# Weights and ternary blocks turned by DMA transposes in place of TensorE transposes

**Trace summary.** One profiled execution on the slowest core, in us unless ns is written; L12 is line 12 of the kernel. 1 busy time (PEld: TensorE's weight loads), 2 busy tenths in 40 slices (PEclk: granted clock), 3 DMA queues, 4 the chain that ended last, 5 costly groups with the idle time before them and its releaser, 6 DMA issues.

```text
span 1388.1 us, 29043 instructions
## 1 busy us (share of the span) xinstructions
PE 1264.1 (91%) x11394; PEld 732.2 (53%) x11502; DVE 879.8 (63%) x2053; ACT 583.4 (42%) x1165; POOL 385.6 (28%) x328
## 2 busy tenths in 40 slices
PE   6878899999999999999988979998998998799998
PEld 3346677788544444444454554444445555565553
DVE  6869999988432222004667784869895666666751
ACT  3547899999432222220323252422222423242520
POOL 3001100000243233221142110533430089994300
PEclk9989999999999999999999989999999997789999
DMA  7214453210254236752113110443440001110001
GB/s 218 80 55 122 124 169 112 83 53 26 62 124 102 76 91 145 221 134 76 46 18 92 33 47 0 124 105 89 117 121 1 0 33 60 58 39 1 1 24 38
DMA packets 73926, 108.30 MB, mean 78 GB/s; under 512 B 14920, under 2 KB 31816, under 8 KB 73800
## 3 DMA queue, kind: packets, MB, share of 16 engines
q1 hardware_dynamic: 49288, 74.73, 17.2%
q0 software_dynamic: 18816, 23.07, 9.4%
q10 hardware_dynamic: 5696, 8.76, 2.0%
HBM read 121.22 MB, written 2.10 MB: 89 GB/s over the span
## 4 chain that ended last, share of the span: by engine, by line
PE 67%; DVE 24%; issue 4%; ACT 3%; DMA 2%; DVEq 0%; SPq 0%; ACTq 0%
PE psum L675 41%; PE psum L1027 7%; PE psum L1351 4%; PE psum L684 3%; PE psum L913 2%; DVE stats L2150 2%; DVE big L2366 2%; DVE big L2360 2%; PE psum L1039 1%; DMA ybuf<-in_ctx_dram 1%; PE psum L888 1%; PE psum L690 1%; DVE big L2118 1%; PE psum L1339 1%; PE psum L906 1%
## 5 line engine op out<-in xcount | busy, mean ns | idle before, releaser
L675 PE MATMUL psum<-y_mem,ring_hi 128*128 128x512 bf16 x867 | 265.1, 385 | 11.6 <-DVE y_mem L2088 4.1
L3146 POOL TENSOR_TENSOR ring_lo<-stage,ring_hi 128x512 bf16<-128x512 f32 x128 | 152.0, 1212 | 192.5 <-DMA ring_hi<-in_L_xattn_Wff_dram 76.3
L675 PE MATMUL psum<-ring_hi,y_mem 128*128 128x512 bf16 x551 | 165.1, 385 | 5.9 <-DVE ring_lo L2703 3.3
L675 PE MATMUL psum<-y_mem,ring_lo 128*128 128x512 bf16 x440 | 169.5, 385 | 0.3
L675 PEld LDWEIGHTS psum<-y_mem,ring_hi 128*128 (+1 forms) x896 | 87.2, 99 | 112.2 <-issue 9.2
L1473 ACT ACTIVATE big<-psum 100x512 bf16<-100x512 f32 (+3 forms) x208 | 109.7, 560 | 26.4 <-PE psum L684 20.3
L675 PE MATMUL psum<-ring_lo,y_mem 128*128 128x512 bf16 x347 | 115.3, 384 | 3.6 <-issue 1.7
L3141 POOL DMA_DIRECT2D ring_hi<-in_L_xattn_Wff_dram x12 | 9.6, 799 | 347.0 <-DVE big L2385 307.2
L2474 DVE TENSOR_TENSOR side<-psum,ybuf 128x512 f32<-128x512 f32 x32 | 22.1, 692 | 117.0 <-ACT ybuf L1718 117.0
L675 PEld LDWEIGHTS psum<-ring_hi,y_mem 128*128 128x128 bf16 x576 | 56.8, 99 | 72.1 <-issue 7.9
L2366 DVE TENSOR_TENSOR big<-psum,big 100x512 bf16<-100x512 f32 x128 | 87.0, 680 | 9.0 <-ACT big L1473 8.4
(11 more groups left out here) (291 smaller groups left out, 2801.3 us busy)
## 6 DMA issues: line engine op xcount, KB each, us to landing
big<-in_ctx_dram SPq DMA_DIRECT2D x64, 200.0 KB
stage<-in_L_xattn_Wff_dram SPq DMA_DIRECT2D x12, 1024.0 KB, 5.3
ybuf<-in_ctx_dram SPq DMA_DIRECT2D x50, 200.0 KB
ring_hi<-in_L_xattn_Wff_dram POOLq DMA_DIRECT2D x12, 512.0 KB, 7.4
ybuf<-in_L_ffn_W_fc_dram ACTq DMA_DIRECT2D x16, 256.0 KB, 3.7
ybuf<-in_L_ffn_W_proj_dram ACTq DMA_DIRECT2D x16, 256.0 KB, 4.2
stage<-in_L_ffn_W_fc_dram SPq DMA_DIRECT2D x4, 1024.0 KB, 5.1
stage<-in_L_ffn_W_proj_dram SPq DMA_DIRECT2D x4, 1024.0 KB, 5.4
```

The source lines that it names most:

```text
L675: ins = pe.matmul(bank, l, r, start=n == 0, stop=n == len(passes) - 1)
L3146: ins = pool.tensor_tensor(lo[:, k], src[:, k], hi[:, k], ALU.subtract)
```

**Starting point.**

| what | value |
|---|---|
| time, median of 3 runs (lowest to highest) | 1397.01 us (1394.51 to 1399.2) |
| span of the profiled execution | 1388.1 us |
| TensorE matmul busy | 1264.1 us, 91% |
| VectorE busy | 879.8 us, 63% |
| ScalarE busy | 583.4 us, 42% |
| GpSimd busy | 385.6 us, 28% |
| DMA, mean over the span | 78 GB/s |
| chain that ended last | PE 67%, DVE 24%, issue 4%, ACT 3%, DMA 2% |

**Computes.**

```python
r = sigmoid(einsum('btc,dc->btd', xr, W_r))          # L0 ffn: W_r, W_k, W_v
k = einsum('btc,dc->btd', xk, W_k)
out = r * einsum('btc,dc->btd', square(relu(k)), W_v)
...
return context @ Wout.T * gain                        # L1 xattn: Wout
...
qkv = x @ W_qkv.T + b_qkv                             # L1 attn: W_q, W_k, W_v
return out @ W_out.T + b_out                          # and W_out
...
h = einsum('btd,hd->bth', x, absmean(W_fc))           # L1 ffn: entries -1, 0, 1
h = layernorm(gelu(h), ln_w, ln_b)
return einsum('bth,dh->btd', h, absmean(W_proj))
```

**Change tried.** Entries of the kind "x" (three mixing weights, Wout, and the four weights of the second attention) no longer go into the ring by GpSimd. Their high part is loaded into `ybuf` (one buffer for all), the low part is written in quarters over `spare` and over the parts of the staging buffer that have been read, and the sync engine turns both into the ring with eight DMA transposes of 128x512. A ternary block is written over its own staging buffer and turned by four. The sync engine waits for each turn before it loads the next weight but one into that staging buffer; GpSimd waits for it before it loads the next high part. The slot of the ring is waited for by the sync engine ahead of the turn and not by GpSimd ahead of the load. `turn_weight` and `turn_ternary` leave TensorE, ScalarE and VectorE.

```diff
-            entry(("mixn", n), "n", rows(a["L0_ffn_W_" + n]))
+            entry(("mixn", n), "x", rows(a["L0_ffn_W_" + n]))
...
-            entry(("w1n", "o"), "n", rows(a["L1_attn_W_out"]))
+            entry(("w1n", "o"), "x", rows(a["L1_attn_W_out"]))
...
+        def raw_of(e):
+
+            return stage[:, e % STAGED].rearrange("p k n -> p (k n)").bitcast(BF16).rearrange("p (c n) -> p c n", n=D)
+
+        turn_hi = ybuf.rearrange("p i n -> p (i n)").bitcast(BF16).rearrange("p (k n) -> p k n", k=KC)
+
+        def turn_lo(e):
+
+            return (spare[:].bitcast(BF16), raw_of(e)[:, 0], raw_of(e)[:, 1], raw_of(e)[:, 2])
...
-            def turn_weight(w, h):
-                wait_split(pe, w)
-                for x, part in enumerate(w_of(w)):
-                    for z in range(2):
-                        key = "turn", w, x, z
-                        bank = open_bank(key, h).bitcast(BF16).rearrange("p (c n) -> p c n", c=2)
-                        for c2 in range(2):
-                            for c in range(KC):
-                                ins = pe.transpose(bank[:, c2, c * P:(c + 1) * P],
-                                                   part[:, c, (2 * z + c2) * P:(2 * z + c2 + 1) * P], identb[:])
-                        ins.then_inc(ready_of(key), 1)
-                    yield
-
             def wait_turned(w):
-                for x in range(2):
-                    for z in range(2):
-                        evacuated(pe, ("turn", w, x, z))
+                pe.wait_ge(weight_turned, turned_by[w])
...
-                for t in range(4, 8):
-                    for z in range(2):
-                        evacuated(pe, ("tt", t, z))
+                wait_turned(TERNARY[7])
...
-            rest = itertools.chain(blend(norms("mix", 0), itertools.chain(fold(0, 0), turn_weight(("mixn", "r"), 1), turn_weight(("mixn", "k"), 1))),
-                                   turn_y("mix", 0), turn_weight(("mixn", "v"), 0), mixing(0), gate(0), squares(0))
+            rest = itertools.chain(blend(norms("mix", 0), fold(0, 0)), turn_y("mix", 0), mixing(0), gate(0), squares(0))
...
-            def turn_weight(w, h):
-                for x, part in enumerate(w_of(w)):
-                    key = "turn", w, x, 0
-                    bank = produced(act, key)
-                    produced(act, ("turn", w, x, 1))
-                    act.activation(part[:, 0:2, :], bank.bitcast(BF16).rearrange("p (c n) -> p c n", c=2), ACT.Copy)\
-                        .then_inc(freed_of(key), 1)
-                    yield
...
+            def turn_block(e):
+                sp.wait_ge(pool_split, e + 1)
+                key = key_of[e]
+                if entries[e][0] == "x":
+                    wait_slot(sp, e)
+                    for k in range(KC):
+                        sl = slice(k * P, (k + 1) * P)
+                        sp.dma_start_transpose(w_of(key)[0][:, :, sl], turn_hi[:, k]).then_inc(weight_turned, 16)
+                        sp.dma_start_transpose(w_of(key)[1][:, :, sl], turn_lo(e)[k]).then_inc(weight_turned, 16)
+                else:
+                    t = e - W["fc", 0]
+                    if t % 2 == 0:
+                        wait_slot(sp, e)
+                    for k in range(KC):
+                        sp.dma_start_transpose(ternary_of(t)[:, :, k * P:(k + 1) * P], raw_of(e)[:, 2 * k]).then_inc(weight_turned, 16)
+                sp.wait_ge(weight_turned, turned_by[key])
+
             def stage_block(e):
                 i = e
                 if i >= STAGED:
-                    sp.wait_ge(pool_split, i - STAGED + 1)
+                    if entries[i - STAGED][0] == "n":
+                        sp.wait_ge(pool_split, i - STAGED + 1)
+                    else:
+                        turn_block(i - STAGED)
                 sp.dma_start(stage[:, i % STAGED], entries[e][1]).then_inc(stage_loaded[i % STAGED], 16)
...
+            for e in range(len(entries) - STAGED, len(entries)):
+                turn_block(e)
...
+                elif entries[e][0] == "x":
+                    if highs[1]:
+                        pool.wait_ge(weight_turned, highs[1])
+                    else:
+                        pool.wait_ge(rows_summed, 2 * B)
+                    highs[1] = turned_by[key_of[e]]
+                    pool.dma_start(turn_hi, entries[e][1]).then_inc(high_loaded, 16)
+                    highs[0] += 1
+                    pool.wait_ge(*staged)
+                    pool.wait_ge(high_loaded, 16 * highs[0])
+                    for k in range(KC):
+                        ins = pool.tensor_tensor(turn_lo(e)[k], src[:, k], turn_hi[:, k], ALU.subtract)
+                        if k < KC - 1:
+                            ins.then_inc(pool_part, 1)
+                            parts[0] += 1
+                            pool.wait_ge(pool_part, parts[0])
+                    ins.then_inc(pool_split, 1)
+                    pool.wait_ge(pool_split, e + 1)
                 else:
                     pool.wait_ge(*staged)
                     t, w = e - W["fc", 0], 0 if e < W["proj", 0] else 1
                     if t == 0:
                         pool.wait_ge(thr_ready, 1)
-                    if t % 2 == 0:
-                        wait_slot(pool, e)
-                    sign = ternary_of(t)
+                        pool.wait_ge(weight_turned, highs[1])
                     pool.wait_ge(pool_split, e)
                     for k in range(KC):
-                        pool.tensor_scalar(sign[:, k], src[:, k], thr[:, w:w + 1], None, ALU.is_gt).then_inc(pool_part, 1)
+                        pool.tensor_scalar(turn_hi[:, k], src[:, k], thr[:, w:w + 1], None, ALU.is_gt).then_inc(pool_part, 1)
...
-                        ins = pool.tensor_tensor(sign[:, k], sign[:, k], below[:, k], ALU.subtract)
+                        ins = pool.tensor_tensor(raw_of(e)[:, 2 * k], turn_hi[:, k], below[:, k], ALU.subtract)
                     ins.then_inc(pool_split, 1)
```

More of the change, by code:

```diff
@@ L283, in build @@
         pool_part = sem("pool_part")
+        weight_turned = sem("weight_turned")
         group_ready = sem("group_ready")
@@ L339, in build @@
         for n in "rkv":
-            entry(("mixn", n), "n", rows(a["L0_ffn_W_" + n]))
+            entry(("mixn", n), "x", rows(a["L0_ffn_W_" + n]))
         for n in ("Wqj", "Wkj", "Wqi", "Wki", "Wvj", "Wout", "Wvi"):
-            entry(("win", n), "n", rows(a["L1_xattn_" + n]))
+            entry(("win", n), "x" if n == "Wout" else "n", rows(a["L1_xattn_" + n]))
         for i, n in enumerate("qkv"):
-            entry(("w1n", n), "n", rows(a["L1_attn_W_qkv"][i * D:(i + 1) * D, :]))
-        entry(("w1n", "o"), "n", rows(a["L1_attn_W_out"]))
+            entry(("w1n", n), "x", rows(a["L1_attn_W_qkv"][i * D:(i + 1) * D, :]))
+        entry(("w1n", "o"), "x", rows(a["L1_attn_W_out"]))
         for i in range(4):
@@ L372, in projT @@
             return ternary_of(4 + c // 4)[:, c % 4, :]
+        turned_by, n_turns = {}, 0
+        for e, (kind, _) in enumerate(entries):
+            if kind != "n":
+                n_turns += KC * (2 if kind == "x" else 1)
+                turned_by[key_of[e]] = 16 * n_turns
+        def raw_of(e):
[3 more added lines that the diff above has]
+            return (spare[:].bitcast(BF16), raw_of(e)[:, 0], raw_of(e)[:, 1], raw_of(e)[:, 2])
         def wait_slot(eng, e):
@@ L1294, in win_out @@
                     yield
-            def turn_ternary(t, h):
-                wait_split(pe, TERNARY[t])
-                for z in range(2):
[L1299 to L1305, removed]
-                yield
             def widen(h):
@@ L1315, in widen @@
                     if h == 0 and u == 0:
-                        for z in range(2):
-                            evacuated(pe, ("tt", i, z))
+                        wait_turned(TERNARY[i])
                     product(bank, [(cut(ym[h], lambda x: x[:, k, u * P:(u + 1) * P]), (ternary_of(i)[:, k, :], None))
@@ L1405, in _ @@
             run(logits(0, 1))
-            run(blend(mix_out(1), turn_weight(("win", "Wout"), 1), logic(0)))
+            run(blend(mix_out(1), logic(0)))
             third = fold(2, 0)
@@ L1419, in _ @@
             abreast(ending, turned, 3)
-            run(blend(norms("a1", 0), itertools.chain(turn_weight(("w1n", "q"), 0), turn_weight(("w1n", "k"), 0), turn_weight(("w1n", "v"), 0))))
+            run(norms("a1", 0))
             run(blend(win_out(1), turn_y("a1", 0)))
-            run(blend(heads(1, 0), itertools.chain(norms("a1", 1), turn_y("a1", 1)), turn_weight(("w1n", "o"), 0)))
+            run(blend(heads(1, 0), itertools.chain(norms("a1", 1), turn_y("a1", 1))))
             bias_row(1, 0)
@@ L1430, in _ @@
             some(ending, 1)
-            ternary = itertools.chain(*(turn_ternary(t, 0) for t in range(8)))
-            some(ternary, 2)
             run(ending)
```

(8 more changed lines are left out.)

**After the run.** Faster: a run takes 1.3% less time than it did.

The changed kernel took 1374.76 us (1373.68 to 1379.55, 4 runs) beside 1395.76 us for the kernel before: 0.9865 of it, 95% interval 0.9838 to 0.9892. Two later comparisons gave 0.9881 (0.9859 to 0.9903) and 0.9841 (0.9817 to 0.9866).

A forecast was written before the change was run, and what follows sets the result against it. Bound by TensorE for most of its length (busy 91%), and by short TensorE-VectorE alternations where stages begin. 1397 - 17 (TensorE's saving) + 3 (given back at the last ternary block) = 1383 us, range 1370 to 1412.

The forecast's parts named there:

- the DMA turns would be hidden: Second attention's four weights: serial DMA turns, about 10 us each, fit in GpSimd's 81.49 us idle before the bias row.
- The bound of 20 us per turn: Second attention: four weight turns stay hidden up to 20 us each, about 2.5 us per DMA transpose.
- The mis-sized term: Removed transposes and evictions: two thirds of TensorE's share, 17 us, shorten the time.
- TensorE's 25 us: Whole kernel: 24 removed groups of 16 transposes at 1.06 us each take 25 us of TensorE.
- the six groups there: Ahead of the second attention: transposes of three weights, not all on the path, as VectorE also makes statistics.
- The 3 us given back at the last ternary block: Last ternary block: 5 us left for a turn of about 5 plus latency, so 3 us is lost.
- The way to a slower kernel: Bias row and last ternary block: transposes over 3 us make weights 20 us late, about 1420 us; slower 0.29.

**Why the prediction was right.**

The time, 1374.76 us, lies in the range of 1370 to 1412, and the way it went was forecast. The gain was larger than forecast: about 19 us over three comparisons (0.9865, 0.9881, 0.9841), against 14.

- Main cause: the turns on TensorE, 384 transposes in 24 groups with 24 evictions each on VectorE and ScalarE, stood for the most part on the path. With no turn at all, and nothing in its place, the kernel took 0.9850 of its time, 20 us less; the change gave 17 us beside it (0.9881, with overlapping intervals). Moved alone, the eight weights gave 15 us and the eight ternary blocks 5.
- That the DMA turns would be hidden, since GpSimd stood idle 81.49 us before the second attention's bias row, was right. A turn took 11.7 us where 10 was estimated, GpSimd still stood idle 36.21 us, and no product shows a wait of over 0.5 us of the kind that late weights left there when every turn was doubled. The bound of 20 us per turn was right too: with each weight turned twice (24.2 us) TensorE waited 19.57 us at the bias row, and the kernel was 26 us slower than the changed one. Not forecast was that the cross-attention's output weight, Wout, comes next to its limit: TensorE waited 9.41 us for it then.
- The mis-sized term was the share of the removed work that shortens the time: two thirds of TensorE's 25 us, 17 us, and nothing for the evictions, against 20 us measured without any turn. The reading behind it failed ahead of the second attention: the six groups there were counted as in part hidden, because VectorE makes statistics meanwhile. But VectorE's evictions stood between those statistics: they took 4.41 us in the kernel before and 2.61 in the changed one, with only an eighth of the transposes but all evictions still 4.39, and with short evictions but all transposes 3.67. The stretch became 4.37 us shorter. Over the whole kernel, shortening the evictions alone gave 6.7 us and cutting the transposes to an eighth alone 7.7, against 20 for taking both away; neither cut is clean, so the exact division is not shown.
- TensorE's 25 us was about right, but by luck, as two errors cancel. A group's 1.06 us counts the end of its last transpose, and the next product starts 0.90 us after the group's start; but five of the 24 groups ran at a granted clock of 0.50 and took 1.66 to 1.80 us. Together they took about 26 us, an estimate from the trace of the kernel before.
- The 3 us given back at the last ternary block, split just before TensorE needs it, did not show there. The turn took 6.4 us where 5 was estimated, and by the median landing it was there about 0.3 us ahead of the product that uses it in one trace and about 4 us in another; TensorE waited 1.43 and 2.01 us for VectorE there, and 1.43 with no turn at all. The worry was well placed all the same: with the ternary blocks turned twice TensorE waited 13.44 us there and the kernel lost 10 us. As a whole the changed kernel stood 2.9 us above the one with no turn, which the noise does not tell from nothing; a cost of that size elsewhere is not ruled out.
- The way to a slower kernel, over 3 us per DMA transpose, was not met: a transpose of 128 KB takes 1.31 us in a row.

What stays open is how the gain divides between the engines in the other stretches; the two partial removals only show that neither engine's share by itself is the gain.

**What to carry to other kernels.**

Work that alternates between engines (transpose, evict, next transpose) is priced as a chain: removing one link shows up partly as a wait for the other. That another engine is busy meanwhile is no reason to count a side task as hidden: where that engine also does a part of the task, as VectorE's copies between the statistics here, the task delays what the next stage waits for. A slower path for a side task is a gain where its whole length fits into an idle stretch of the engine that feeds it, as here 47 us of serial turns in 81 us of waiting; compare lengths with deadlines and not speeds with speeds. Doubling the hidden cost shows which deadline is next.

**What the hardware showed.**

- A DMA transpose of 128x512 bf16 within SBUF holds the sync engine's queue 1.27 us, with a step of 1.31. The packets of that queue rose from 17.2% of 16 engines' span of 1388.1 us to 22.3% of 1377.6; over 96 transposes that is 0.71 us of all engines for each, an estimate. So issue and not the moving seems to set the step; no run shows it. Eight of them, 1 MB, take 11.7 us where a plain load of 1 MB lands in 5.4. The Trainium skill (Advanced Engine Details and Errata, section X-Bar Transpose (TRN2)) has transposes as fast as regular DMAs; in these traces they took twice as long, in pieces of 128 KB, and that decides here.
- Idle products that keep the granted clock up made no difference that can be told: with 24 of them ahead of the mixing products the clock was 1.00 in the 12 us around them (the higher level, 2.4 GHz), with none 0.59 (a mean between the two levels), with the first products at 0.63 us instead of 0.38. In another trace the same 24 began at a granted clock of 0.50 and took 7.18 us instead of 5.35.
